# Graph attention on one core: the places of six TensorE transposes of packed mask words in TensorE's order

### What does this kernel compute?

```python
Wh = x @ W
e = (Wh @ a1)[:, None] + (Wh @ a2)[None, :]
e = where(e > 0, e, 0.2 * e)
e = where(adj > 0, e, -9e15)
h = softmax(e, axis=1) @ Wh
out = layernorm(x + elu(h))
```

### Which lines change?

The function that places the turns is rewritten. Pair e (slabs 2e and 2e + 1) is turned ahead of the products of the step given here; pairs 1 to 8 and 10 stay at step 2e - 1.

| pair | 9 | 11 | 12 | 13 | 14 | 15 |
|---|---|---|---|---|---|---|
| step before | 17 | 20 | 20 | 22 | 24 | 26 |
| step after | 16 | 21 | 22 | 23 | 25 | 27 |
| DVE round that packs its second slab | 17 | 21 | 22 | 23 | 24 | 26 |

```diff
-    PAIR_LEAD = 4
...
+        def turned_ahead_of(e):
+            if e == SLABS // 2 + 1:
+                return SLABS
+            return 2 * e - 1 if e <= LATE_PAIRS else max(2 * e - 3, LATE_PAIRS + e)
+
         def pairs_ahead_of(p):
-            return [e for e in range(1, NG * SLABS // 2)
-                    if not by_dma(e) and (2 * e - 1 if e <= LATE_PAIRS else max(2 * LATE_PAIRS, 2 * e - PAIR_LEAD)) == p]
+            return [e for e in range(1, NG * SLABS // 2) if not by_dma(e) and turned_ahead_of(e) == p]
```

### What does the profiler show before the change?

One profiled execution on the slowest core, in us unless ns is written; L12 is line 12 of the kernel. 1 busy time (PEld: TensorE's weight loads), 2 busy tenths in 40 slices (PEclk: granted clock), 3 DMA queues, 4 the chain that ended last, 5 costly groups with the idle time before them and its releaser, 6 DMA issues.

```text
span 1000.1 us, 24012 instructions
## 1 busy us (share of the span) xinstructions
PE 965.9 (97%) x9098; PEld 850.9 (85%) x9098; DVE 924.6 (92%) x2379; ACT 887.9 (89%) x1038; POOL 202.4 (20%) x210
## 2 busy tenths in 40 slices
PE   7899779999999999999999999999999999999996
PEld 7798779988888888888888888888888888888885
DVE  5999888799999999999999999999998989999996
ACT  5899999799998999989998998999998988999861
POOL 0244021021311212021221302131131203112131
PEclk9999989999999999999999999999999999999998
DMA  9787799999999999999999999999999999999910
GB/s 293 274 318 245 260 330 342 281 340 323 297 304 301 345 328 326 318 290 351 333 320 317 328 309 327 348 310 321 334 307 319 322 302 311 331 346 321 320 31 27
DMA packets 226341, 301.34 MB, mean 301 GB/s; under 512 B 70256, under 2 KB 95024, under 8 KB 226096
## 3 DMA queue, kind: packets, MB, share of 16 engines
q10 hardware_dynamic: 142992, 251.49, 80.5%
q1 hardware_dynamic: 83232, 48.29, 18.2%
HBM read 280.82 MB, written 4.23 MB: 285 GB/s over the span
## 4 chain that ended last, share of the span: by engine, by line
PE 64%; DMA 12%; DVE 11%; ACT 7%; issue 3%; ACTq 2%; POOL 0%; DVEq 0%; SPq 0%; POOLq 0%
PE acc L1118 30%; PE psT L1121 28%; DMA slabs<-in_adj_dram 11%; ACT mask L494 3%; PE acc L1124 3%; DVE x_sign L768 3%; ACT x_sign L538 3%; ACTq L322 2%; PE acc L1059 1%; DVE shared L781 1%; DVE shared L789 1%; DVE values L719 1%; PE psT L1049 1%; DVE scratch L781 1%; DVE shared L759 0%
## 5 line engine op out<-in xcount | busy, mean ns | idle before, releaser
L1118 PE MATMUL acc<-values,shared 128*128 128x258 f16 x3840 | 858.7, 272 | 4.7 <-DVE scratch L803 2.7
L1121 PE MATMUL psT<-values,shared 128*128 128x258 f16 x3584 | 797.7, 273 | 0.0
L494 ACT ACTIVATE mask<-slabs 128x2048 uint8<-128x2048 int32 x256 | 487.3, 1905 | 53.0 <-DMA slabs<-in_adj_dram 29.4
L1118 PEld LDWEIGHTS acc<-values,shared 128*128 128x128 fp8e4 x3840 | 376.7, 98 | 56.9 <-issue 4.3
L1121 PEld LDWEIGHTS psT<-values,shared 128*128 128x128 fp8e4 x3584 | 343.3, 96 | 52.7
L538 ACT ACTIVATE x_sign<-s_row,steep_t 128x512 uint8<-128x512 f32 x512 | 338.8, 711 | 6.6 <-DVE shared L781 5.3
L768 DVE TENSOR_SCALAR x_sign<-s_row,neg_t 128x512 uint8<-128x512 f32 x512 | 248.9, 527 | 0.0
L789 DVE SCALAR_TENSOR_TENSOR shared<-shared 128x256 int32<-128x256 int32 x448 | 205.8, 500 | 0.0
L781 DVE SCALAR_TENSOR_TENSOR shared<-shared,x_sign 128x256 int32<-128x256 int32 x448 | 186.2, 456 | 4.8 <-issue 2.1
L421 POOL TENSOR_TENSOR scratch<-mean_wh,empty 128x512 f32<-128x512 f32 x15 | 18.4, 1229 | 391.7 <-DVE rden L819 391.7
L762 DVE SCALAR_TENSOR_TENSOR shared<-mask,shared 128x256 int32<-128x256 int32 x118 | 66.8, 566 | 4.1
(11 more groups left out here) (121 smaller groups left out, 536.4 us busy)
## 6 DMA issues: line engine op xcount, KB each, us to landing
slabs<-in_adj_dram ACTq DMA_DIRECT2D x464, 512.0 KB, 8.8
slabs<-in_adj_dram SPq DMA_DIRECT2D x48, 512.0 KB, 5.6
values<-in_x_dram SPq DMA_DIRECT2D x16, 256.0 KB, 5.6
scratch<-in_x_dram ACTq DMA_DIRECT2D x16, 256.0 KB, 8.2
s_row<-s_line SPq DMA_DIRECT2D x1, 3840.0 KB, 11.9
out_dram<-scratch ACTq DMA_DIRECT2D x15, 256.0 KB, 11.3
shared<-shared SPq DMA_TRANSPOSE x112, 8.5
out_dram<-scratch SPq DMA_DIRECT2D x4, 64.0 KB, 1.5
```

Of the source, the lines that this page charges most:

```text
L494: nc.scalar.activation(mask[n % MB], slab[n % RING], ACT.Sign).then_inc(mask_ready, 1)
L1118: ins = mm(acc[r][:, 0:2 * C1], pos[:, at:at + P], values_of[:, 0:2, :], start=start, stop=stop and apart, skip_group_check=True)
L1121: return mm(neg_acc[r][:, 0:2 * C1], neg[:, at:at + P], values_of[:, 2:4, :], start=start, stop=stop, skip_group_check=True)
```

### How fast was the old version?

| | |
|---|---|
| time, median of 3 runs | 1001.87 us (1001.78 to 1002.26) |
| the profiled execution's own time | 1001.91 us |
| its span | 1000.1 us |
| PE busy | 965.9 us (97%) |
| DVE busy | 924.6 us (92%) |
| ACT busy | 887.9 us (89%) |
| POOL busy | 202.4 us (20%) |

### What happened to the run time?

Run time stayed within half a per cent, down by 0.4%.

With the change the kernel takes 999.22 us (median of 20 runs, 995.06 to 1003.88); the kernel before, in 20 runs, takes 1002.32 us (999.84 to 1010.93). The ratio is 0.996, with a 95% interval of 0.9945 to 0.9975: 2.5 to 5.5 us are gone. The profiled execution took 999.59 us, with a span of 997.7 us.

What follows compares the result with a forecast made beforehand. From 121 to 160 us TensorE and VectorE were taken to hold each other up, with TensorE nearly always busy later; 7.8 us plus 0.3 made 8.1, less 2 left 6, so 996.0 us, range 993.4 to 999.6 us.

Steps and rivals of the forecast that it cites:

- The gain up to group two: Ahead of slab 24: products of slab 20 start when words are ready, 7.8 us gained; with pair nine's turn 8.1 us.
- VectorE's wait for pair eleven: VectorE's rounds 22 and 23 wait about 1 us for pair eleven's turn, but end about when TensorE wants them.
- The strongest opposite case: VectorE waits behind slabs 20 and 21, rounds return 3.7 us late, about 1005 us; chance of slower overall 0.04.
- Pair nine: its 0.3 us: Pair nine's turn moves into TensorE's idle time ahead of slab 16, another 0.3 us gained.
- The give-back at group two: At group two's start TensorE, arriving early, waits for group one's eviction and combination; 2 us taken back.

### Why the prediction had the direction and the range right and the size too large

The main cause of the measured gain is that TensorE no longer waits ahead of its products of slab 20 for turns (transposes) of pairs of slabs whose words VectorE packs only up to two rounds later. Those two waits, 5.6 us, are gone from the trace, and with them the fall of the clock behind them, 2.1 us. With pairs eleven to fifteen moved and pair nine left in its old place the kernel took 0.9957 of the time before (0.9935 to 0.9979); the whole change took 0.996 (0.9945 to 0.9975). The median, 999.22 us, lies only 0.4 us inside the upper end of the range.

**The gain up to group two: right, to the tenth by luck.** The prediction gave 8.1 us, from TensorE's own rate, with slabs 20 to 23 run one after the other and the clock's fall counted. Measured from the first product of group one (slab 16), TensorE was ready for slab 32, the first of group two, after 60.4 us instead of 68.5 us: 8.1 us. The chain behind it holds as well: in the kernel before, slab 20's words were ready at 136.9 us, but its products stood behind two waiting turns and began at 142.8 us, and some 21 of them then ran 0.215 us apart instead of 0.115 us, up to 147.6 us (2.1 us lost). The Trainium skill, "PSUM — Partial Sum Buffer", section "Engine vs sequencer instructions", says that matmuls start and complete in program order. This trace agrees: no product of slab 20 passed the turn that began at 142.4 us. The terms of the sum are less exact than their total. It let slab 20 begin with words ready at 136.9 us; with the change they were ready at 135.0 us, and it began at 135.7 us. It left out the turn of pair fourteen, which now comes behind slab 24. It put 0.33 us for a turn and 3.61 us for a slab, where a turn takes 0.22 us and a slab 3.66 us.

**VectorE's wait for pair eleven: right in kind.** The wait of VectorE's packing rounds for this turn was put at about 1 us, without effect. After the change VectorE waits twice for a turn between 126 and 146 us, 4.0 us for pair ten and 1.8 us for pair eleven. TensorE's products still followed without a gap up to 150 us. The strongest opposite case, in which VectorE's rounds come back late and are never made up, did not occur.

**Pair nine: its 0.3 us can't be seen by themselves.** With its turn back behind slab 16 the kernel took 998.48 us, the same within the intervals. The trace of that run does show that the turn in the gap ahead of group one may do more: see the last section.

**The give-back at group two: the term that was mis-sized.** The prediction said that TensorE, arriving early at group two, would wait until ScalarE had evicted and VectorE had combined the sums of group one, and took back 2 us, a size that it did not work out. The wait is there and took 2.78 us. But behind it the granted clock was 0.57 from 184 to 188 us, and some 16 products ran at half pace, 1.2 instead of 2.4 GHz, which cost another 1.65 us. The prediction had counted the clock where a gap goes away and not where one comes. Its reason, that ScalarE and VectorE cannot be 8 us earlier at once, did not hold either: with the whole change and ScalarE's eviction of group one put one slab earlier in its order, slab 32 began at 181.63 us instead of the 189.69 us of the kernel before, without a wait, and no wait over 1 us came behind it. So 4.4 us and not 2 go back, and 8.1 - 4.4 = 3.7 us remain; the medians differ by 3.1 us, the ratio says 4.0 us (2.5 to 5.5), and 5.9 us were forecast. The Trainium skill, "Advanced Engine Details and Errata", section "Clock Domains", says in a footnote that the array's clock is gated to 1.2 GHz when idle; this trace agrees, with a grant of 0.57 right behind the 2.78 us of idle time.

**Where the wait comes from: shown.** With the change ScalarE does the eviction of group one behind the comparison of slab 34 and a mask that waits for its load; it began at 182.93 us, when TensorE had been through with slab 31 since 181.3 us. With the eviction one slab earlier in ScalarE's order it began at 179.13 us, TensorE went from slab 31 to slab 32 without a gap, and the clock stayed full. With 20 extra products in the gap instead, the products behind it ran at full clock too: 39 in the stretch from 184 to 188 us against 21. So the slow clock there follows the idle time.

**What full loads cost in later groups is beside the change, as far as these runs can tell.** With the loads of group three and later cut to half and the engines' work left as it is, the kernel before took 996.94 us and the change 993.98 us: 3.0 us apart, as with full loads (3.1 us), while each became 5 us shorter. With the eviction one slab earlier as well it took 990.38 us, 3.6 us less.

**What stays open:** with the eviction one slab earlier and halved loads the kernel took 6.6 us less than the kernel before with halved loads, and not 8.1 us. In their traces 7.8 us are won between the first products of groups one and two. Of these 0.7 us are missing in the end because the first product of group one came later in that execution, and only 0.3 us went behind group two's start. It isn't known how the 20 extra products lengthen the waits of later groups, which made that kernel 1004.68 us with full loads and 992.99 us with halved ones.

### What carries over to other kernels?

In an engine that works in order, a step that prepares later work belongs where its input is ready; put too early, it holds up work that could have run: here it cost 5.6 us of waiting and about 2 us of slow clock. Before a gain is added up, follow the engine that becomes faster to the next place where it meets the others, and price the wait there with the slow clock behind it. And where single runs lie 9 us apart, take away the shared resource that varies, here half of the loads: differences of 3 us then stand out, since the runs lie within 2.1 us.

### What did the runs show of the hardware that had not been expected?

An idle time of one length did not always lower the clock. Ahead of group one TensorE idles for 2.04 us in the kernel before and in the run with only the late pairs moved. In the first the products behind it kept full pace, as they did in two other runs with the same 2.04 us (only pairs eleven and twelve moved; the kernel before with halved loads). In the run with only the late pairs moved the grant was 0.50 from 122 to 124 us, and slab 16's products took about 1.6 us longer: pair nine's turn followed 5.27 us after the first product instead of 3.68 us. With pair nine's turn inside this gap, as in the change, it is split into 1.03 and 0.62 us, and the grant from 120.5 to 124 us was 1.00.

Twenty products, about 2 us of TensorE's time at 181 us, were followed by longer waits several hundred us behind them: TensorE's waits for the combination at the starts of later groups went from 2.9 to 11.3 us, and all 12 runs were above 1001 us. With the loads of these groups halved no such wait is left, and that kernel took 992.99 us. What links the two is not known.
